# Layer 2's edge pass: one gather for each edge tile into a ring of 64 buffers, with slots and landing counts read from registers

## The chip, the core and the metric

The kernel runs on one core of one Trainium2 chip. The metric is the device time of one execution in microseconds (us). The engines are named as the profile names them: PE (TensorE; PEld is its weight load), DVE (VectorE), ACT (ScalarE), POOL (GpSimd) and SP (SyncE). Engines wait for each other through semaphores. A DMA that POOL issues with a list of row numbers (DMA_INDIRECT) is called a gather here.

## The reference

Four graph layers run one after the other on 6250 nodes with 256 features and 106250 edges that are sorted by destination. Each layer normalizes its input, applies relu, runs its own message passing and adds the result to x. Only layer 2 is changed:

```
h = jnp.maximum(_layernorm(x, axis=-1), 0.0)
x = x + _L2_gnn_ref(h, src, dst, edge_weight, w_nbr, w_own, bias)

h = x @ w_nbr                                  # inside _L2_gnn_ref, x is the h above
msgs = adj_vals[:, None] * h[edge_src]
agg = segment_sum(msgs, edge_dst, num_segments=x.shape[0])
return agg + x @ w_own + bias
```

Everything is float32.

## The kernel before

Nodes and edges are cut into tiles of 128: ET = 831 edge tiles, 49 node tiles with nodes in them (NT = 50 with padding). Since edges are sorted by destination, an edge tile touches one node tile or a few consecutive ones. The setup at the start of the kernel makes a list of **steps**: each step is a pair of one edge tile and one node tile, in order, and a step moves on either to the next edge tile or to the next node tile. That makes 831 + 49 - 1 = 879 pairs, padded to K = 880 steps. In the setup, `tk` is a step's edge tile and `nkc` its node tile. Both are found on DVE with one step per partition (128 x 7), and lists for later use are written to DRAM by SP (lines 971 to 974: five DMAs of 896 single numbers each) and read back where they are needed. POOL meanwhile gathers destination, source and weight of every step's edges (line 1017: `gdst`, `gsrc`, `gw`). From them come, for each step, the source node of its 128 edges (`srcI`, one column per step), the position of each edge's destination in the step's node tile (`relS`, out of range for edges that belong to another node tile) and the weight (`wS`).

Layer 2 has two stages.

The **node stage** (`node_stage(2, ...)`, lines 1718 to 1721) first finishes layer 1 (`Layer1End`): SP loads rows of x (`xr`, line 1670), DVE divides by the softmax sums (`prepare`, then `first`, line 1700, and `plus`, line 1705) and takes the statistics of each node tile (line 826). POOL turns the statistics of five tiles at a time into a scale and a shift (lines 767 to 780), ACT normalizes (line 800), PE turns the tile and multiplies it by `w_nbr`, and SP stores the product in `table[2]`. The turned tiles stay in `hT`.

The **edge pass** (`edge_sum`, line 597, called with 16 buffers) runs over the 880 steps, on four engines at once. All of it is unrolled except that node numbers come from registers:

- POOL gathers for step k the 128 source rows of `table[2]` (128 KB) into buffer G[k % 16] (line 623). From step 16 on it waits until step k - 16 has been multiplied (`s_m`).
- DVE builds the step's selection matrix `one` (line 632) in one of four buffers, and adds the product of step k - 3 to the node tile's sum in `acc` (line 639). Once every 16 steps it reads 16 node numbers into registers (line 182).
- PE waits for `one`, for the gather (`gathered`, one semaphore for each of the 16 buffers) and for a free bank, then multiplies (line 660). A multiplication of this float32 shape is two MATMUL records in the trace. Every 17 steps it also multiplies a node tile by `w_own` (lines 664 and 666, six records), which DVE adds (line 644).
- SP loads two weights at the start and has nothing else to do.

So an edge tile whose edges spread over two node tiles takes two steps and is gathered twice.

Of the kernel before, what the change touches and what calls it, by code (L numbers as in the profile page):

```python
# [34 lines left out]
SLOTS = 4  # L35


def build(nc, a, out):
# [65 lines left out]
    node_s = dram("step_slots", [3, KP], I32)  # L104
    wbig = dram("wbig", [D, 2 * D])
# [8 lines left out]
    with top:  # L114
# [482 lines left out]
        def edge_sum(u, rows, acc, hT, w_own, bias):  # L597

            with Stage() as se:
                G = [se.sb(f"G{j}", [P, D]) for j in range(u)]  # L600
# [16 lines left out]
                s_g = [se.sem(f"s_g{j}") for j in range(u)]  # L617
                with nc.Block() as block:
                    @block.gpsimd
                    def _(pool):  # L620
                        for k in range(K):
                            freed(pool, s_m, k - u + 1)
                            pool.indirect_dma_start(G[k % u][:, :], None, rows,  # L623
                                                    bass.IndirectOffsetOnAxis(ap=srcI[:, k:k + 1], axis=0)).then_inc(s_g[k % u], 16)
# [22 lines left out]
                    @block.sync  # L647
                    def _(sp):
                        sp.dma_start(w_sb[:, :, :], w_own.rearrange("(c p) n -> p c n", p=P)).then_inc(s_w, 16)
                        sp.dma_start(b_sb[:, :], bias.rearrange("(a n) -> a n", a=1)).then_inc(s_w, 16)  # L650

                    @block.tensor
                    def _(pe):
                        pe.wait_ge(s_w, 32)

                        def scatter(k, j):
# [229 lines left out]
        with Stage() as st0:  # L886
# [5 lines left out]
            with Stage() as st:  # L892
# [4 lines left out]
                with Stage() as sx:  # L897
# [11 lines left out]
                    slot = sx.sb("slot", [P, 3, KB], I32)  # L909
# [30 lines left out]
                    with nc.Block() as block:  # L940
                        @block.sync
                        def _(sp):
# [26 lines left out]
                            sp.wait_ge(s_nd, 1)  # L969
# [10 lines left out]
                            sp.wait_ge(s_ndd, 80)  # L980
# [49 lines left out]
                        def _(dve):  # L1030
# [28 lines left out]
                            link(nc.vector.tensor_scalar(slot[:, :, :], slot[:, :, :], SLOTS - 1, None, ALU.bitwise_and))  # L1059
                            nc.vector.tensor_copy(nki[:, :], nkc[:, :]).then_inc(s_nd, 1)  # L1060
# [590 lines left out]
        with Stage() as s12:  # L1651
# [6 lines left out]
            class Layer1End:  # L1658

                R, w = 20, None  # L1660

                def begin(self, st):
# [3 lines left out]
                    self.s_over, self.s_plus, self.s_den = st.sem("s_over"), st.sem("s_plus"), st.sem("s_den")  # L1666

                def load(self, sp, n):
                    freed(sp, self.s_plus, n - self.R + 1)
# [13 lines left out]
                def scalar(self, act, n):  # L1683
                    pass

                def weights(self, pe):
                    pass
# [28 lines left out]
            with Stage() as st2:  # L1716
                hT = st2.sb("hT2", [P, NT, D])
# [4 lines left out]
                edge_sum(U2, table[2], x_sb, hT, a["L2_gnn_w_own"], a["L2_gnn_bias"])  # L1722
# [356 lines left out]
```

## Time and profile before

| what | us |
|---|---|
| median of 3 runs (5768.24 to 5771.99) | 5768.85 |
| profiled execution: span from first to last instruction | 5764.7 |
| between span and median (start and end around it) | 4.15 |
| stretch 0 to 153: setup | 153 |
| stretch 2910 to 3000: node stage of layer 2 | 90 |
| stretch 3000 to 4105: edge pass of layer 2 | 1105 |

The page of the profile gives no time for the profiled execution other than its span, so the 4.15 us are taken as a constant. The stretches are cut by hand at the places where one stage's instructions end and the next one's begin. The granted clock of TensorE is given as a share of 2.4 GHz; 0.50 is 1.2 GHz. A unit that is busy most of a stretch need not be what sets its length: the rows below show for each engine what it waited for.

### The profile page before, as it was taken

To read this page: it belongs to the slowest core of one execution; us is meant where nothing else is said; L and a number is where in the kernel's file an instruction comes from. 1 tells how busy PE (TensorE), PEld (TensorE's weight loads), DVE (VectorE), ACT (ScalarE), POOL (GpSimd) and SP (SyncE) were. 2 spreads that over 40 slices of the span, in tenths; PEclk is the share of its full clock that TensorE was granted. 3 is DMA by queue.
4 is the path that set the end of the run, shared out by engine and by line. 5 is a ranking of instruction groups with operands and counts; after the bars stand their busy time and mean duration, and the time that the engine had idled before them with its cause. 6 is when DMAs were issued, how large, how long until landed. Compare 5 with 4: busy or idle time off the path is not lost. (4 is left out here: it accounts for less than half of the span.)

```text
span 5764.7 us, 74657 instructions
## 1 busy us (share of the span) xinstructions
PE 4268.5 (74%) x16531; PEld 2595.5 (45%) x16531; DVE 3914.0 (68%) x9327; ACT 2398.0 (42%) x6675; POOL 3740.8 (65%) x4356
## 2 busy tenths in 40 slices
PE   2789999999995665656667888887775666566688
PEld 1545555555573444444444444444433444344444
DVE  5589999999974555565555555555566766767653
ACT  2489999999952333333340000000013333333322
POOL 3477777777726777777747777777427777777300
PEclk9999999999997777777787776777787778787799
DMA  7463333333335555555433333333435555555331
GB/s 158 159 183 105 104 104 105 104 105 104 105 113 149 139 145 142 142 145 140 131 114 105 105 105 105 106 105 106 133 98 141 149 143 147 145 146 148 101 110 45
DMA packets 486586, 711.70 MB, mean 123 GB/s; under 512 B 215550, under 2 KB 325459, under 8 KB 485993
## 3 DMA queue, kind: packets, MB, share of 16 engines
q0 software_dynamic: 171200, 474.81, 29.8%
q1 hardware_dynamic: 308546, 225.56, 13.6%
q10 hardware_dynamic: 6416, 6.55, 0.3%
q8 instruction: 160, 2.62, 0.2%
q14 instruction: 264, 2.15, 0.1%
HBM read 626.15 MB, written 76.66 MB: 122 GB/s over the span
## 5 line engine op out<-in xcount | busy, mean ns | idle before, releaser
L273 POOL DMA_INDIRECT G<-table,srcI x1760 | 1674.6, 951 | 584.2 <-issue 498.1
L542 PE MATMUL pS<-G,one 128*128 128x260 f32 (+1 forms) x3520 | 1206.8, 482 | 193.2 <-DVE G L427 96.5
L1386 POOL DMA_INDIRECT G<-table,srcI x880 | 837.3, 951 | 339.2 <-ACT zt L1412 192.2
L475 ACT ACTIVATE acc<-pS x1760 | 691.1, 393 | 783.6 <-PE pS L542 536.2
L623 POOL DMA_INDIRECT G<-table,srcI x880 | 833.8, 948 | 282.4 <-issue 157.8
L1523 PE MATMUL pM<-zt,one 128*128 128x512 f32 x1760 | 916.8, 602 | 74.3 <-DVE zt L1469 73.5
L660 PE MATMUL pM<-G,one 128*128 128x256 f32 x1760 | 748.8, 546 | 222.2 <-DVE one L632 104.7
L1412 ACT ACTIVATE zt<-G,a4S 128x128 f32<-128x128 f32 x2640 | 855.6, 388 | 0.0
L542 PEld LDWEIGHTS pS<-G,one 128*128 128x128 f32 x3520 | 594.0, 212 | 264.4 <-issue 209.8
L660 PEld LDWEIGHTS pM<-G,one 128*128 128x128 f32 x1760 | 396.9, 259 | 563.5 <-DVE one L632 434.3
L1484 DVE TENSOR_TENSOR acc<-acc,pM 128x512 f32 x880 | 597.3, 679 | 52.6 <-PE pM L1523 52.6
L639 DVE TENSOR_TENSOR acc<-acc,pM 128x256 f32 x880 | 369.9, 420 | 321.0 <-PE pM L660 314.2
L427 DVE TENSOR_TENSOR G<-G,pX 128x256 f32<-128x256 f32 (+1 forms) x1320 | 582.3, 497 | 0.0
L800 ACT ACTIVATE y<-acc,shift,rstd 128x256 f32<-128x256 f32 x150 | 88.2, 589 | 1146.1 <-POOL shift L780 1139.8
L343 DVE TENSOR_REDUCE self_s<-pD 128x64 f32<-128x192 f32 (+1 forms) x138 | 47.1, 391 | 707.1 <-DMA G<-table,srcI 707.1
L1514 PE MATMUL pE<-w2s,hid 100*128 100x256 f32 x1760 | 525.6, 380 | 0.0
L1514 PEld LDWEIGHTS pE<-w2s,hid 100*128 100x128 f32 x1760 | 334.9, 190 | 421.1 <-issue 420.2
L1409 ACT ACTIVATE zt<-G,a4S 128x256 f32<-128x256 f32 x880 | 438.4, 498 | 57.1 <-DVE zt L1456 57.1
L1463 DVE TENSOR_TENSOR zt<-pE,zt 128x768 f32<-128x768 f32 x440 | 417.8, 949 | 7.1 <-PE pE L1514 7.1
L1523 PEld LDWEIGHTS pM<-zt,one 128*128 128x128 f32 x1760 | 314.9, 189 | 211.4 <-issue 169.8
L632 DVE TENSOR_SCALAR one<-iota,relS,wS 128x128 f32<-128x128 f32 x880 | 316.2, 360 | 62.2 <-PE pM L660 37.7
L531 PE MATMUL pD<-parts,oneT 128*128 x1760 | 284.8, 176 | 49.5 <-DVE oneT L330 35.0
(322 smaller groups left out, 5493.8 us busy)
## 6 DMA issues: line engine op xcount, KB each, us to landing
G<-table,srcI POOLq DMA_INDIRECT x3520, 2.8
relT<-step_rel SPq DMA_DIRECT2D x220, 256.0 KB
a10T<-step_a SPq DMA_DIRECT2D x660, 30.0 KB
far<-step_rec SPq DMA_DIRECT2D x224, 64.0 KB
table<-row SPq DMA_DIRECT2D x100, 128.0 KB, 1.7
acc<-zero SPq DMA_DIRECT2D x21, 512.0 KB, 4.5
step_a<-part SPq DMA_DIRECT2D x7, 960.0 KB
table<-row SPq DMA_DIRECT2D x50, 132.0 KB, 1.8
```

The lines of the kernel that those rows point to most:

```text
L273: pool.indirect_dma_start(G[:, par * C + j, 0:ROW], None, tab, bass.IndirectOffsetOnAxis(ap=srcI[:, k:k + 1], axis=0)).then_inc(s_g[par * ...
L427: ins = nc.vector.tensor_tensor(z, z, w.unsqueeze(3).broadcast_to([P, 2, 4, F]), ALU.mult)
L475: nc.scalar.activation(tile(whole, to[j]), sum_of(of[j]), ACT.Copy).then_inc(s_out, 1)
L542: nc.tensor.matmul(sum_of(of[j]), one[:, par * C + j, :], G[:, par * C + j, :], start=False, stop=True, skip_group_check=True).then_inc(s_ ...
L623: pool.indirect_dma_start(G[k % u][:, :], None, rows, bass.IndirectOffsetOnAxis(ap=srcI[:, k:k + 1], axis=0)).then_inc(s_g[k % u], 16)
L660: nc.tensor.matmul(pM[j % R][:, :], one[j % R][:, :], G[j][:, :], start=True, stop=True).then_inc(s_m, 1)
L1386: pool.indirect_dma_start(G[:, k % GS, :], None, table[0], bass.IndirectOffsetOnAxis(ap=srcI[:, k:k + 1], axis=0)).then_inc(s_g[k % GS], 16)
L1409: nc.scalar.activation(zt[:, zi:zi + 4, :], g, ACT.Copy, scale=a4S[:, 0, k:k + 1])
L1412: ins = nc.scalar.activation(zt[:, to, :], g[:, 0:m + 2:m + 1, :], ACT.Copy, scale=a4S[:, 1 + m, k:k + 1])
L1484: nc.vector.tensor_tensor(to, to, pM[k % 2][:, :], ALU.add).then_inc(s_acc, 1)
L1514: nc.tensor.matmul(pE[q % 2][:, s, :, :], hid[q % 2][:, s, :], w2s[:, :], start=True, stop=True).then_inc(s_e, 1)
L1523: nc.tensor.matmul(pM[k % 2][:, :], one[q % 2][:, s, :], z_of(q)[:, s, :, :], start=True, stop=True).then_inc(s_m, 1)
```

## The change

In the edge pass POOL gathers each of the 831 edge tiles once, in order, into a ring of 64 buffers (tile e into slot e % 64). Its source rows come from a new array `srcT` with one column per edge tile. Before the gather of tile e it waits for step e - 16 (`e - RING + 1 + SPREAD`, SPREAD is 48), which is enough since the last step of tile e - 64 is at most step e - 16. All gathers are counted in order by SP, which waits for each slot's semaphore and then raises `s_land` by one. PE reads, once every 16 steps, the landing count that each step needs and its slot from a list into registers (`stepT`), and each step waits on `s_land` with that register and takes its operand from the ring by the slot register. The diff, cut to its core:

```diff
-                G = [se.sb(f"G{j}", [P, D]) for j in range(u)]
+                G = se.sb("G", [P, RING, D])
+                stepT = se.sb("stepT", [1, 2, KP], I32)
...
                     def _(pool):
-                        for k in range(K):
-                            freed(pool, s_m, k - u + 1)
-                            pool.indirect_dma_start(G[k % u][:, :], None, rows,
-                                                    bass.IndirectOffsetOnAxis(ap=srcI[:, k:k + 1], axis=0)).then_inc(s_g[k % u], 16)
+                        for e in range(ET):
+                            freed(pool, s_m, e - RING + 1 + SPREAD)
+                            pool.indirect_dma_start(G[:, e % RING, :], None, rows,
+                                                    bass.IndirectOffsetOnAxis(ap=srcT[:, e:e + 1], axis=0)).then_inc(s_g[e % RING], 16)
...
+                        sp.dma_start(stepT[:, :, :], node_t.rearrange("(a q) k -> a q k", a=1)).then_inc(s_list, 16)
+                        for e in range(ET):
+                            sp.wait_ge(s_g[e % RING], e // RING * 16 + 16)
+                            sp.sem_inc(s_land, 1)
...
                         def scatter(k, j):
+                            if j == 0:
+                                entries(landed, 0, k, 1, ET)
+                                entries(slot, 1, k, 0, RING - 1)
                             pe.wait_ge(s_one, k + 1)
-                            gathered(pe, u, s_g, k, j)
+                            pe.reg_alu(tiles_in, pe.to_reg(landed[j]), 1, ALU.max)
+                            pe.wait_ge(s_land, tiles_in)
                             freed(pe, s_acc, added(k - R))
-                            nc.tensor.matmul(pM[j % R][:, :], one[j % R][:, :], G[j][:, :], start=True, stop=True).then_inc(s_m, 1)
+                            nc.tensor.matmul(pM[j % R][:, :], one[j % R][:, :], tile(G, slot[j]), start=True, stop=True).then_inc(s_m, 1)
```

The setup makes the two lists (landing count and slot of each step), and SP writes them with two more DMAs of 896 numbers, between the existing five and what is queued behind them:

```diff
+                            link(nc.vector.tensor_scalar(etile[:, 1, :], tk[:, :], 0.0, None, ALU.add))
+                            nc.vector.tensor_scalar(etile[:, 0, :], tk[:, :], 1.0, None, ALU.add).then_inc(s_nd, 1)
+                            nc.vector.tensor_scalar(etile[:, 1, :], etile[:, 1, :], RING - 1, None, ALU.bitwise_and).then_inc(s_nd, 1)
...
+                                for q in range(2):
+                                    sp.dma_start(node_t[q, :].rearrange("(b p) -> p b", p=P), etile[:, q, :]).then_inc(s_ndd, 16)
...
-                            sp.wait_ge(s_ndd, 80)
+                            sp.wait_ge(s_ndd, 112)
```

`srcT` is made at the start of layer 2's node stage: SP loads the edges' sources in seven DMAs of up to 64 KB, DVE turns them to float32 (two copies, behind a wait for all seven), PE transposes them (seven times) and ACT writes them to `srcT` as integers (two activations). Each of these stands ahead of the engine's first work on node tiles:

```diff
+                    if n == 0:
+                        for b in range(KB):
+                            many = self.tiles_of(b)
+                            sp.dma_start(self.srcR[0:many, b, :], src_pad[...].rearrange("(t p) -> t p", p=P)).then_inc(self.s_src, 16)
                     freed(sp, self.s_plus, n - self.R + 1)
...
+                    dve.wait_ge(self.s_src, 16 * KB)
+                    nc.vector.tensor_copy(self.srcF[:, 0:KB - 1, :], self.srcR[:, 0:KB - 1, :]).then_inc(self.s_sf, 1)
+                    last = self.tiles_of(KB - 1)
+                    nc.vector.tensor_copy(self.srcF[0:last, KB - 1, :], self.srcR[0:last, KB - 1, :]).then_inc(self.s_sf, 1)
...
+                        act.wait_ge(self.s_st, 1)
+                        nc.scalar.activation(srcT[:, 0:4 * P], self.pS[0][:, :], ACT.Copy)
+                        nc.scalar.activation(srcT[:, 4 * P:ET], self.pS[1][:, 0:ET - 4 * P], ACT.Copy)
...
+                    pe.wait_ge(self.s_sf, 2)
+                        ins = nc.tensor.transpose(self.pS[...], self.srcF[0:many, b, :], ident[0:many, 0:many])
```

On PE, at the start of the edge pass, the instructions stand like this before (17 multiplications, then one node tile's own product):

```order
L660 MATMUL pM_14<-G_14,one_14 128x256 x17
L664 MATMUL pO_14<-b_sb,ones 128x256
L666 MATMUL pO_14<-w_sb,hT_12 128x256 x2
L660 MATMUL pM_14<-G_14,one_14 128x256 x17
L664 MATMUL pO_14<-b_sb,ones 128x256
```

and like this in the changed kernel:

```order
L669 TENSOR_LOAD stepT x2
L679 REGISTER_ALU
L682 ISA
L682 MATMUL pM_14<-G,one_14 128x256
L679 REGISTER_ALU
L682 ISA
L682 MATMUL pM_14<-G,one_14 128x256
```

Each step has got two register instructions ahead of its multiplication, and two register loads stand ahead of each 16 steps.

On DVE, at the start of layer 2's node stage, where `den` holds the softmax sums, before:

```order
L1674 TENSOR_SCALAR den_13<-acc1_9 128x200
L1675 RECIPROCAL den_13<-den_13 128x200
L1700 TENSOR_TENSOR acc1_9<-acc1_9,den_13 128x256 x3
L1705 TENSOR_TENSOR acc1_9<-acc1_9,xr0_13 128x256
L1700 TENSOR_TENSOR acc1_9<-acc1_9,den_13 128x256
```

and now:

```order
L1711 TENSOR_SCALAR den_13<-acc1_9 128x200
L1712 RECIPROCAL den_13<-den_13 128x200
L1714 CAST srcF_13<-srcR_13 128x768
L1716 CAST srcF_13<-srcR_13 63x128
L1748 TENSOR_TENSOR acc1_9<-acc1_9,den_13 128x256 x3
L1753 TENSOR_TENSOR acc1_9<-acc1_9,xr0_13 128x256
```

The two copies of the sources came in between the reciprocal and the first node tile.

On SP, in the setup, where the lists of the steps are written, now:

```order
L993 DMA step_node_i<-nki 128x7x1
L994 DMA step_node_f<-nkc 128x7x1
L996 DMA step_slots<-slot 128x7x1 x3
L998 DMA step_tiles<-etile 128x7x1 x2
L1001 DMA wbig<-in_L_gnn_W_li 64x64
```

Before, the row of `step_tiles` is not there, and `wbig` follows directly on `step_slots`.

## Rows read from the trace of the kernel before

**Rows 1.** Edge pass, 2990 to 4110: line, engine, operation, count | busy, mean ns | idle before, releasers
```profile
L623 POOL DMA_INDIRECT G<-table,srcI x880 | 833.8, 948 | 282.4 <-issue 157.8 <-PE pM L660 110.0 <-ACTq L618 14.7
L660 PE MATMUL pM<-G,one 128*128 128x256 f32 x1760 | 748.8, 546 | 222.2 <-DVE one L632 104.7 <-issue 95.5 <-DMA G<-table,srcI 8.7
L639 DVE TENSOR_TENSOR acc<-acc,pM 128x256 f32 x880 | 369.9, 420 | 321.0 <-PE pM L660 314.2 <-issue 0.6
```

**Rows 2.** Timeline of POOL: start, us, instruction, [idle before <- releaser]
```profile
3000.26 1.10 POOL L623 DMA_INDIRECT G<-table,srcI  x1 [14.66 <-ACTq L618]
3003.02 0.95 POOL L623 DMA_INDIRECT G<-table,srcI  x1 [0.30 <-issue]
3004.27 0.95 POOL L623 DMA_INDIRECT G<-table,srcI  x1 [0.30 <-issue]
...
3499.93 0.94 POOL L623 DMA_INDIRECT G<-table,srcI  x1 [0.30 <-PE pM L660]
3501.18 0.94 POOL L623 DMA_INDIRECT G<-table,srcI  x1 [0.30 <-issue]
...
4100.87 0.94 POOL L623 DMA_INDIRECT G<-table,srcI  x1 [0.30 <-issue]
```

**Rows 3.** Landing of line 623's gathers, from issue
```profile
DMA to landing us min/median/max: 2.7/2.8/4.5
```

**Rows 4.** Stretches: bounds, length, busy (count) by engine, PEclk, DMA share, GB/s
```profile
3000.00:4105.00 1105.00, 886.44 (x2059) 476.18 (x2060) 622.05 (x1809) 0.00 (x0) 833.82 (x880) 0.70 0.36 105
3512.88:3519.70 6.82, 6.82 (x15) 4.62 (x16) 2.64 (x8) 0.00 (x0) 5.21 (x6) 0.50 0.36 112
3157.89:3164.72 6.83, 4.06 (x15) 2.05 (x13) 5.29 (x17) 0.00 (x0) 5.00 (x7) 1.00 0.31 99
```

**Rows 5.** PE's register loads in layer 1's pass: duration ns min/median/max
```profile
L248 PEldq TENSOR_LOAD <-lists x220: 1101/1105/1126, 1812.8 to 5422.8; - x110
```

**Rows 6.** Timeline of PE in layer 1's pass, register-addressed; two register loads before the last
```profile
2315.28 0.17 PE L549 MATMUL pS<-nought 128*128 128x1 bf16 x1
2315.31 0.17 PE L531 MATMUL pD<-parts,oneT 128*128 x1
2315.33 0.69 PE L542 MATMUL pS<-G,one 128*128 128x260 f32 x2
2315.85 0.17 PE L549 MATMUL pS<-nought 128*128 128x1 bf16 x1
2315.88 0.17 PE L531 MATMUL pD<-parts,oneT 128*128 x1
2317.72 0.78 PE L542 MATMUL pS<-G,one 128*128 128x260 f32 x2 [1.67 <-issue]
```

**Rows 7.** Timelines of SP, DVE and ACT at the start of layer 2's node stage
```profile
2909.91 8.67 SPq L1670 DMA_DIRECT2D xr<-x  x18
...
2910.26 1.40 DVE L1675 RECIPROCAL den<-den 128x200 f32<-128x200 f32 x1
2911.70 1.10 DVE L1700 TENSOR_TENSOR acc<-acc,den 128x256 f32<-128x256 f32 x3
...
2927.51 1.09 ACT L800 ACTIVATE y<-acc,shift,rstd 128x256 f32<-128x256 f32 x2 [18.50 <-POOL shift L780]
```

**Rows 8.** Landing of line 1670's loads, from issue
```profile
DMA to landing us min/median/max: 2.1/2.5/4.5
```

**Rows 9.** Timelines of SP and DVE in the setup
```profile
36.53 2.43 SPq L971 DMA_DIRECT2D step_node_i<-nki  x1
...
66.92 0.25 SPq L981 DMA_DIRECT2D nodeR<-step_node_i  x1
...
67.34 0.86 DVE L1063 CAST dstK<-gdst 128x896 f32<-128x896 int32 x1 [38.76 <-DMA gdst<-dst_pad,tki]
68.24 1.46 DVE L1065 TENSOR_SCALAR relK<-dstK,base 128x128 f32<-128x128 f32 x7
```

**Rows 10.** Setup's gathers, line 1017
```profile
DMA to landing us min/median/max: 3.7/18.8/23.0
```

**Rows 11.** DMA packets from 30 to 70 us: queue, count, MB, share of 16 engines
```profile
q1 hardware_dynamic: 9629, 1.23, 70.2%
q0 software_dynamic: 581, 1.23, 45.0%
```

More of the change, by code:

```diff
@@ L35 @@
 SLOTS = 4
+RING = 64
 def build(nc, a, out):
@@ L104, in build @@
     node_s = dram("step_slots", [3, KP], I32)
+    node_t = dram("step_tiles", [2, KP], I32)
     wbig = dram("wbig", [D, 2 * D])
@@ L595, in _, with edge_sum @@
                         over_chunks(pe, chunk)
-        def edge_sum(u, rows, acc, hT, w_own, bias):
+        def edge_sum(u, rows, acc, hT, srcT, w_own, bias):
             with Stage() as se:
-                G = [se.sb(f"G{j}", [P, D]) for j in range(u)]
+                G = se.sb("G", [P, RING, D])
+                stepT = se.sb("stepT", [1, 2, KP], I32)
                 R = 4
@@ L616, in edge_sum @@
                 s_one, s_m, s_acc = (se.sem(n) for n in ("s_one", "s_m", "s_acc"))
-                s_g = [se.sem(f"s_g{j}") for j in range(u)]
+                s_land, s_list = se.sem("s_land"), se.sem("s_list")
+                s_g = [se.sem(f"s_g{j}") for j in range(RING)]
+                SPREAD = (N - 1) // P
                 with nc.Block() as block:
@@ L654, in _, with entries @@
                         pe.wait_ge(s_w, 32)
+                        pe.wait_ge(s_list, 16)
+                        landed, slot = {}, {}
+                        tiles_in = pe.alloc_register("tiles_in")
+                        def entries(of, q, k, low, high):
+                            _, values = nc.values_load_multi_w_load_instructions(
+                                stepT[0:1, q, k:k + 16], engines=[pe.engine], min_val=low, max_val=high,
+                                skip_runtime_bounds_check_because="the setup counts a step's edge tile among the edge tiles")
+                            of.update(enumerate(values))
                         def scatter(k, j):
+                            if j == 0:
+                                entries(landed, 0, k, 1, ET)
+                                entries(slot, 1, k, 0, RING - 1)
                             pe.wait_ge(s_one, k + 1)
-                            gathered(pe, u, s_g, k, j)
+                            pe.reg_alu(tiles_in, pe.to_reg(landed[j]), 1, ALU.max)
+                            pe.wait_ge(s_land, tiles_in)
                             freed(pe, s_acc, added(k - R))
-                            nc.tensor.matmul(pM[j % R][:, :], one[j % R][:, :], G[j][:, :], start=True, stop=True).then_inc(s_m, 1)
+                            nc.tensor.matmul(pM[j % R][:, :], one[j % R][:, :], tile(G, slot[j]), start=True, stop=True).then_inc(s_m, 1)
                             n = own_at(k)
@@ L1660, in build, with tiles_of @@
                 R, w = 20, None
+                def tiles_of(self, b):
+                    return min(P, ET - b * P)
                 def begin(self, st):
@@ L1666, in begin @@
                     self.s_over, self.s_plus, self.s_den = st.sem("s_over"), st.sem("s_plus"), st.sem("s_den")
+                    self.srcR, self.srcF = st.sb("srcR", [P, KB, P], I32), st.sb("srcF", [P, KB, P])
+                    self.pS = [st.ps(f"pS{j}", [P, 512]) for j in range(2)]
+                    self.s_src, self.s_sf, self.s_st = st.sem("s_src"), st.sem("s_sf"), st.sem("s_srct")
                 def load(self, sp, n):
+                    if n == 0:
+                        for b in range(KB):
+                            many = self.tiles_of(b)
+                            sp.dma_start(self.srcR[0:many, b, :], src_pad[b * P * P:(b * P + many) * P].rearrange("(t p) -> t p", p=P)).then_inc(self.s_src, 16)
                     freed(sp, self.s_plus, n - self.R + 1)
@@ L1683, in scalar @@
                 def scalar(self, act, n):
-                    pass
+                    if n == 0:
+                        act.wait_ge(self.s_st, 1)
+                        nc.scalar.activation(srcT[:, 0:4 * P], self.pS[0][:, :], ACT.Copy)
+                        nc.scalar.activation(srcT[:, 4 * P:ET], self.pS[1][:, 0:ET - 4 * P], ACT.Copy)
                 def weights(self, pe):
-                    pass
+                    pe.wait_ge(self.s_sf, 2)
+                    for b in range(KB):
+                        many = self.tiles_of(b)
+                        ins = nc.tensor.transpose(self.pS[b // 4][:, b % 4 * P:b % 4 * P + many], self.srcF[0:many, b, :], ident[0:many, 0:many])
+                    ins.then_inc(self.s_st, 1)
                 def tensor(self, pe, n):
@@ L1716, in build @@
             with Stage() as st2:
-                hT = st2.sb("hT2", [P, NT, D])
+                hT, srcT = st2.sb("hT2", [P, NT, D]), st2.sb("srcT", [P, ET], I32)
                 node_stage(2, x_sb, rstd, shift, [D],
@@ L1721, in build @@
                            turn_on_act=True)
[L1722 removed]
+                edge_sum(U2, table[2], x_sb, hT, srcT, a["L2_gnn_w_own"], a["L2_gnn_bias"])
             F3 = D // H3
```

4 lines of the change are left out of this document (2 added, 2 removed).

## The prediction

> **What bounds the kernel now.** I looked first at the edge pass by lines [rows 1]. PE has the most busy time, and its idle time and DVE's point at each other: PE is said to wait for `one` of DVE, DVE for the product of PE. Two engines that wait for each other in turn are usually both held by a third. POOL's row shows it: 880 gathers of 0.948 us, and of its 282 us idle 158 end in "issue" (it waited for nothing), 110 in PE. The timeline of POOL settles what these 110 are [rows 2]. The first 16 gathers wait for no buffer, and from the third on they start 1.25 us apart (3003.02 to 3004.27): 0.95 us of work and 0.30 us before the next. In the middle of the pass, with a wait on PE in front, the distance is the same, 3499.93 to 3501.18, with the same 0.30 us idle, whether the row names PE or nothing. From the first to the last gather it is 4100.87 - 3000.26 = 1100.61 us for 879 distances, **1.252 us each**. So POOL never really waits for a buffer: it issues gathers as fast as it can, and the pass of 1105 us is 880 times its pace plus a tail of some 5 us. PE then takes each gather as it lands, 2.8 us after its issue [rows 3]; the DVE named in PE's idle time had mostly been done long before.
>
> Is there room on PE for a faster pace? Its granted clock is 0.70 on average in the pass [rows 4], a mixture of both levels. At 1.2 GHz and busy throughout it did 15 MATMUL records in 6.82 us, 0.455 us each; with 2060 records in the pass (1760 of the steps, 300 of the own products), 2.34 for a step, that is 1.064 us for a step. At 2.4 GHz it did as many records while busy 4.06 of 6.83 us. So even at the low level throughout PE would need 880 x 1.064 = 936 us.
>
> **What the change removes.** 880 - 831 = 49 gathers. Each is worth one distance of POOL, since POOL sets the length: 49 x 1.252 = **61.4 us less**, which leaves 1041 us for 831 gathers. The new wait of POOL is for step e - 16, in steps the same distance as before at the start of the pass and up to 48 tiles further at its end, so it can't bind where the old one did not. Behind it on POOL is nothing but gathers.
>
> **What it adds in the pass.** PE gets 2 register loads before each 16 steps and 2 register instructions in each step. A register load takes 1.105 us [rows 5]. What a pair leaves open on PE is shown by layer 1's pass: 1.67 us idle between two multiplications, with nothing else to wait for [rows 6]. 55 pairs x 1.67 = 92 us. The per-step instructions have their nearest row there too: three register-addressed multiplications in each round of 0.57 us (2315.31 to 2315.88 between two L531 rows) without any idle time between them; I take them as hidden behind the multiplication before. PE at the low clock throughout then needs 936 + 92 = 1028 us, less than POOL's 1041, so all of this costs nothing at the end. If that cover were gone (a faster POOL), the 92 us would count. The list `stepT` lands while PE waits for its first gather anyway, and POOL needs no step of PE for 16 x 1.25 = 20 us. The landing now goes through SP, one hop more: its engine has nothing else queued, and only the last one counts. No row shows such a hop; between 0 and the 0.30 us that POOL needs from one instruction to the next [rows 2] I take 0.3.
>
> **What it adds in the node stage.** SP issues seven loads before the 18 of `xr`, and 18 took 8.67 us, 0.48 each [rows 7]. The seventh is issued at 2909.91 + 6 x 0.48 = 2912.8 and lands 2.5 us later (2.1 to 4.5) [rows 8], at 2915.3. DVE waits for it behind the reciprocal, with all of the stage's DVE work queued behind that wait. Two copies follow: 768 columns, at most the 0.86 us of the 896-column cast, and 128 columns, a seventh of 1.46 us [rows 9]: 1.1 us. DVE's first division then starts at 2916.4 rather than at 2911.70 [rows 7]: 4.7 us late. It is fully on the path, since ACT had been idle for 18.5 us until POOL's first shift, which follows from DVE's first five statistics, and ACT then works through the tiles. The first `xr`, 7 x 0.48 = 3.4 us later, is there by 2915.8. The transposes of PE and the two activations lie in ACT's 18.5 us. **+4.7 us**; at least 1.1 (the copies alone), at most 6.7 (landing in 4.5).
>
> **What it adds in the setup.** Two more DMAs of 896 single numbers. The five of now are issued from 36.53 and awaited at 66.92 [rows 9]: 30.4 us, 6.1 for one. DVE sits idle for 38.8 us until `gdst` has landed at 67.34, and POOL's gathers that normally land in 2.8 us take 18.8 here [rows 10]: between 30 and 70 us SP's queue has 9629 packets in the 16 engines, the gathers' 581 [rows 11]. All later setup follows from that DVE work. If the gathers are delayed by all of the two additional DMAs, it costs 12.2 us; if they pass them, 0. Nothing excludes either end, so I take the middle, **+6.1 us**. DVE's three more instructions fall into its idle 38.8 us.
>
>
> **The sum.** -61.4 + 0.3 + 4.7 + 6.1 = -50.3 us. Against the profiled execution: 5764.7 - 50.3 = 5714.4 us of span, and with the 4.15 us around it **5718.5 us**.
>
> **Rivals.**
>
> A. *PE is already the pace*, and POOL merely keeps step. Then fewer gathers save nothing and only the additions remain: 5768.85 + 11.1 = 5780. For it: PE is busy 886 of 1105 us, and 110 us of POOL's idle time name PE. Against: POOL's distances are the same in the first 16 gathers, which wait for nobody.
>
> B. *PE becomes the pace and the kernel slower.* The register instructions of a step wait for `one` and for the landing, and could start only when the step before is off the engine; that puts their whole time into each step. Nearest row for it: 0.30 us between POOL's instructions. PE at the low clock: 880 x (1.064 + 0.30) + 92 = 1292 us, 251 more than POOL; total 5718.5 + 251 = 5970. It decides against the kernel before from (1101 - 11 - 1028) / 880 = 0.07 us exposed in each step. For it: PE's clock is already at its low level for more than half of the pass (0.70), and pauses every 16 steps are new. Against: in layer 1's pass three such instructions a round leave no gap [rows 6]. On the clock, the page "TensorE: Matmul & The Clock Gate" (section "Loop structure matters more than you think") holds that a DMA wait between multiplications leaves PE cold; the trace agrees, with 0.70 in a pass where PE waits for landings.
>
> C. *PE is a little late:* 0.04 us exposed per step is 35 us, 1028 + 35 = 1063, 22 more than POOL: 5741. Still faster.
>
> D. *The new writes of the setup cost nothing,* because the 16 engines take the gathers' few packets (581) between the many of the other queue (9629) [rows 11]. The term of 6.1 us falls away: 5712. For it: gathers and lists are in flight at once and each has its own queue. Against: the gathers land after 18.8 us there and after 2.8 elsewhere [rows 3, 10], so they don't get through unhindered. The page "DMA: Bandwidth & Descriptors" of the Trainium skill (section "SWDGE vs HWDGE vs iDMA") speaks for D: an engine serves the queues of both kinds in turn, round robin. These landings don't look like equal turns.
>
> **How the numbers follow.** Forecast 0.69, D 0.15, A 0.04, B 0.05, C 0.05, 0.02 for what I haven't thought of. The bounds of the terms give -61.4 + 1.1 = -60.3, 5708.5, and -61.4 + 0.3 + 6.7 + 12.2 = -42.2, 5726.7; for the smaller forms of C I go up by another 10. Range **5708 to 5737**. A measurement of this kernel tells 0.2% (11.5 us) from no change: faster means under 5757.3, slower over 5780.4. Faster: forecast, D, C and some of the rest, 0.90; A lies at the upper limit of "same", so half of it goes there and half to slower: same 0.03, slower 0.07.
>
> **What would show it.** In the trace of the changed kernel: 831 gathers still 1.25 us apart with 0.30 us idle, and an edge pass of 1044 us. If POOL's gaps grow beyond 0.30 and name PE, it is B or C. PE's clock at or above 0.70, and 1.6 us pauses before every 16th step that don't reach POOL. DVE's first division in the node stage some 4.7 us after the reciprocal, and ACT's first normalization behind it by as much. In the setup DVE's `dstK` at 73 rather than at 67. The prediction is wrong if the distance of gathers changes with their destination in one large ring, or if the register waits cost PE more than 0.07 us a step.

## The result, and the profile after

The changed kernel takes **5713.05 us** (median of 4 runs, 5711.67 to 5723.99), the kernel before 5770.42 beside it (5768.24 to 5775.09): a ratio of 0.9905, 95% interval 0.9894 to 0.9917. It is faster by 57 us; the forecast was 5718.5, its range 5708 to 5737.

The lengths of the stages (us; from one stage's first instruction on POOL to the next one's, or to the first gather of a pass) show where it comes from. `after` is the profile of the timed kernel, with a span of 5722.2, and `again` a second profile of the same kernel, with a span of 5715.3.

| | before | after | again |
|---|---|---|---|
| layer 1: node stage | 145.0 | 152.0 | 146.5 |
| layer 2: node stage | 90.3 | 96.8 | 96.9 |
| layer 2: first gather to layer 3's first instruction | 1110.2 | 1050.5 | 1049.9 |
| layer 3: node stage | 184.5 | 184.4 | 186.1 |
| setup: start of DVE's `dstK` | 67.3 | 67.9 | 65.9 |

Layer 1 is not changed: its 152.0 us are those of one execution (141.4 to 147.9 in all other profiles of this study), and stages whose code is the same differ by 3 to 7 us between profiles. The change itself is two rows: about 60 us less in the pass and 6.5 more in the node stage.

The pass after, by lines (line, engine, operation, count | busy us, mean ns of one | idle before, releasers); they answer to [rows 1]:

```profile
L628 POOL DMA_INDIRECT G<-table,srcT x831 | 789.7, 950 | 269.5 <-PE pM L682 126.8 <-issue 126.2 <-ACTq L623 16.5
L682 PE MATMUL pM<-G,one 128*128 x1760 | 662.5, 506 | 269.8 <-SPq L659 234.8 <-DVE one L637 20.1 <-DVE acc L644 9.2
L644 DVE TENSOR_TENSOR acc<-acc,pM 128x256 f32 x880 | 370.5, 421 | 285.1 <-PE pM L682 279.8 <-issue 0.9
```

POOL still says that half its idle time is PE's. Its timeline (start, us, instruction, idle before) says again that it is not, as [rows 2] did:

```profile
3018.70 0.95 POOL L628 DMA_INDIRECT G<-table,srcT  x1 [0.30 <-issue]
3019.95 0.95 POOL L628 DMA_INDIRECT G<-table,srcT  x1 [0.30 <-issue]
...
3499.31 0.95 POOL L628 DMA_INDIRECT G<-table,srcT  x1 [0.30 <-PE pM L682]
3500.56 0.94 POOL L628 DMA_INDIRECT G<-table,srcT  x1 [0.30 <-PE pM L682]
...
4056.52 0.95 POOL L628 DMA_INDIRECT G<-table,srcT  x1 [0.30 <-issue]
```

The same 0.30 us with either name. From the first gather at 3014.68 to the last are 830 distances of 1.255 us. What has changed is PE's row: it now waits for SP's line 659, that is for landings, under a name that tells the truth where [rows 1] named DVE. PE's timeline, with a pair of register loads ahead of the row at 3512.43, and the row of the stretch (length, busy of PE, PEld, DVE, ACT and POOL, granted clock, DMA share, GB/s):

```profile
3509.75 0.69 PE L682 MATMUL pM<-G,one 128*128 x2 [0.57 <-SPq L659]
3512.43 1.80 PE L682 MATMUL pM<-G,one 128*128 x6 [1.98 <-SPq L659]
3514.76 0.69 PE L682 MATMUL pM<-G,one 128*128 x2 [0.53 <-SPq L659]
...
3518.50 3.77 PE L682 MATMUL pM<-G,one 128*128 x8 [1.81 <-SPq L659]
```
```profile
3019.00:4062.00 1043.00, 781.65 (x2060) 449.02 (x2060) 619.26 (x1805) 0.00 (x0) 786.33 (x828) 0.78 0.36 105
```

After the pause of 1.98 us PE does three steps at once (six records) that had landed meanwhile, and waits for landings again. The pause of 1.81 us has no load in it: SP counted no landing between 3515.84 and 3518.35. The granted clock is 0.78 of 2.4 GHz; it was 0.70 in [rows 4].

The start of layer 2's node stage on SP, DVE, POOL and ACT (against [rows 7]):

```profile
2917.88 3.29 SPq L1705 DMA_DIRECT2D srcR<-src_pad  x7
2921.21 8.74 SPq L1707 DMA_DIRECT2D xr<-x  x18
...
2918.23 1.40 DVE L1712 RECIPROCAL den<-den 128x200 f32<-128x200 f32 x1
2922.61 0.56 DVE L1714 CAST srcF<-srcR 128x768 f32<-128x768 int32 x1 [2.98 <-DMA srcR<-src_pad]
2923.09 0.21 DVE L1716 CAST srcF<-srcR 63x128 f32<-63x128 int32 x1
2923.22 1.08 DVE L1748 TENSOR_TENSOR acc<-acc,den 128x256 f32<-128x256 f32 x3
...
2942.57 1.09 ACT L822 ACTIVATE y<-acc,shift,rstd 128x256 f32<-128x256 f32 x2 [6.14 <-POOL shift L802]
```

DVE's first division comes 5.3 us after the stage's start at 2917.89 (1.8 before), so 3.55 us late. But ACT's first normalization comes 24.7 us after the start, and it was 17.6: 7.1 us late. Another 3.5 us must have been lost between the two, on POOL.

The setup, on SP and DVE (against [rows 9]):

```profile
41.57 8.79 SPq L998 DMA_DIRECT2D step_tiles<-etile  x2
...
76.30 0.25 SPq L1005 DMA_DIRECT2D nodeR<-step_node_i  x1
...
67.91 0.63 DVE L1090 CAST dstK<-gdst 128x896 f32<-128x896 int32 x1 [38.91 <-DMA gdst<-dst_pad,tki]
```

SP has its lists 9.4 us later (76.30, 66.92 before), and DVE's `dstK` has not moved.

### The profile page after: what moved, and what is told of

Its sections match the earlier page's. It is cut to its first block and busy times, and to the rows that moved or that the text cites. A ratio compares the mean times of both kernels' runs of the same rounds, so it can differ in the third digit from the quotient of the medians.

```text
span 5722.2 us, 77338 instructions
## 1 busy us (share of the span) xinstructions
PE 4170.4 (73%) x16538; PEld 2574.1 (45%) x16538; DVE 3916.1 (68%) x9332; ACT 2399.7 (42%) x6677; POOL 3708.9 (65%) x4307
## 5 line engine op out<-in xcount | busy, mean ns | idle before, releaser
L275 POOL DMA_INDIRECT G<-table,srcI x1760 | 1677.0, 953 | 585.6 <-issue 499.8
L1413 POOL DMA_INDIRECT G<-table,srcI x880 | 839.4, 954 | 337.9 <-ACT zt L1439 186.5
L628 POOL DMA_INDIRECT G<-table,srcT x831 | 789.7, 950 | 269.5 <-PE pM L682 126.8
L682 PE MATMUL pM<-G,one 128*128 x1760 | 662.5, 506 | 269.8 <-SPq L659 234.8
L682 PEld LDWEIGHTS pM<-G,one 128*128 128x128 f32 x1760 | 379.3, 241 | 545.4 <-issue 498.6
```

The lines of the kernel that those rows point to most:

```text
L275: pool.indirect_dma_start(G[:, par * C + j, 0:ROW], None, tab, bass.IndirectOffsetOnAxis(ap=srcI[:, k:k + 1], axis=0)).then_inc(s_g[par * ...
L628: pool.indirect_dma_start(G[:, e % RING, :], None, rows, bass.IndirectOffsetOnAxis(ap=srcT[:, e:e + 1], axis=0)).then_inc(s_g[e % RING], 16)
L682: nc.tensor.matmul(pM[j % R][:, :], one[j % R][:, :], tile(G, slot[j]), start=True, stop=True).then_inc(s_m, 1)
L1413: pool.indirect_dma_start(G[:, k % GS, :], None, table[0], bass.IndirectOffsetOnAxis(ap=srcI[:, k:k + 1], axis=0)).then_inc(s_g[k % GS], 16)
```

## Experiments

The theory: POOL's issuing of gathers sets the pass, so 49 gathers fewer are the gain; the node stage pays for the sources' preparation, the setup for its writes. The rivals: PE or the register waits set the pass; the setup's writes are free. After the first four kernels a third question was left: where the node stage's other 3.5 us are.

**The changed kernel again.** No edit.

> The changed kernel once more. Its profiled execution was 8.0 us late already where layer 2's node stage begins (2917.89 against 2909.92), 7.0 of it in layer 1's node stage, whose code the change doesn't touch; it took 5723.99 us, the other three 5711.67 to 5713.72. Theory: the 7 us belong to that one execution. Then this profile has layer 1's node stage at 145 us as before, and the median is 5711 to 5715. Rival: something of the change (two more small writes, a larger program) delays layer 1's node stage in every execution; then 152 us again, and the three faster runs gained more elsewhere than the terms of the sum say.

Measured: 5712.41 us against 5765.08, ratio 0.9906 (0.9889 to 0.9922), with the stages of the table above.

**The 49 gathers put back.** They are read by nobody and spread over the pass:

```diff
+                            if (e + 1) * EXTRA // ET > e * EXTRA // ET:
+                                x = e * EXTRA // ET
+                                if x >= 4:
+                                    pool.wait_ge(s_spare[x % 4], x // 4 * 16)
+                                pool.indirect_dma_start(spare[:, x % 4, :], None, rows, ...srcT[:, e:e + 1]...)
...
```

> The changed kernel with 49 more gathers on POOL, spread evenly over the pass, into four spare buffers that nobody reads. Theory (POOL's pace sets the pass): 49 x 1.255 = 61.5 us more than the changed kernel, about 5774, and the pass at 1105 us again. Rival (PE is the pace, or the gain comes from the deeper ring): the time stays within 5 us of the changed kernel, since PE and DVE do the same work and have the same ring.

Measured: 5771.05 us, ratio to before 1.0011 (1.0001 to 1.0020). Layer 2's pass takes 1110.25 us, and took 1110.20 before the change. The timeline of POOL shows an extra gather (line 637) in its row, as dear as any:

```profile
3502.18 0.95 POOL L631 DMA_INDIRECT G<-table,srcT  x1 [0.30 <-issue]
3503.43 0.95 POOL L637 DMA_INDIRECT spare<-table,srcT  x1 [0.30 <-issue]
3504.68 0.95 POOL L631 DMA_INDIRECT G<-table,srcT  x1 [0.30 <-PE pM L693]
```

With the ring, the registers and SP's counting all in place, 880 gathers give back the whole gain: the number of gathers is what the pass is worth, and nothing else that the change brings in counts in it. The 6 us above the kernel before fit the node stage, which takes 97.8 us here.

**Half the gathers.** Only even edge tiles are gathered; a step of an odd tile multiplies the rows of the tile before it:

```diff
-                        for e in range(ET):
+                        for e in range(0, ET, 2):
...
```

> The changed kernel with only every second edge tile gathered; odd tiles use the rows of the tile before, so layer 2's sums are not the reference's. POOL then needs 416 x 1.255 = 522 us and no longer sets the pace; what is left is the pace of PE and DVE with all register loads and waits in place. Theory: well under POOL's 1043 us, between DVE's busy 620 us and some 850, with PE's clock above 0.78, since PE is never held by landings. Rival (PE's register work nearly binds, at the low clock): about 1028 us.

Measured: 5388.81 us in one run; the pass takes 733.8 us, 0.83 a step, register loads and waits in it. The lines of the pass:

```profile
L682 PE MATMUL pM<-G,one 128*128 x1756 | 534.8, 440 | 104.1 <-DVE one L637 49.5 <-DVE acc L644 34.6 <-SPq L659 16.7
L628 POOL DMA_INDIRECT G<-table,srcT x411 | 390.6, 950 | 280.8 <-PE pM L682 244.4 <-issue 36.3
```

and a stretch of it (columns as above):

```profile
3050.00:3700.00 650.00, 556.51 (x1856) 345.56 (x1854) 534.87 (x1625) 0.00 (x0) 362.26 (x382) 0.91 0.27 78
```

Now POOL really waits for PE (244 us beside half as many gathers, where it was 127), and PE hardly for landings (16.7 us, 234.8 above). That is how the rows look when PE and DVE set the pace: 0.83 us a step, where POOL allows 1050 / 880 = 1.19. So PE had over 0.3 us of room in each step. The granted clock is 0.91 here, 0.78 in the changed kernel.

**Register lists read twice.** This was to double the loads:

```diff
                                 entries(slot, 1, k, 0, RING - 1)
+                                entries(landed, 0, k, 1, ET)
+                                entries(slot, 1, k, 0, RING - 1)
```

> The changed kernel, with both register lists read twice: four register loads for each 16 steps of the pass on TensorE instead of two, 110 more of 1.67 us with the wait around each, 184 us more of TensorE's sequencer. Theory (POOL's 831 gathers set the pace, TensorE waits some 0.3 us of each 1.25): nothing changes, 5712.4 within 3 us, because TensorE's own pace, 0.83 us a step with the loads in, grows by 0.21 us a step to 1.04 and stays under POOL's 1.19. Rival (a load stands on the path, since the ring is short of work ahead when TensorE reads its registers): 55 times up to 3.34 us, at most 184 us, 5896.

Measured: 5714.21 us, ratio 0.9904 (0.9887 to 0.9920). It says nothing on the loads, since the trace has as many as the changed kernel:

```profile
L669 PEldq TENSOR_LOAD <-stepT x110: 1099/1104/1124, 3005.3 to 4029.2; - x110
```

Of the two readings, one of which nobody uses, only one is in the program that ran. So this run is the changed kernel a third time, and the price of a load where it is not covered was not measured; that it is covered here follows from `half`, which has all of them in its 0.83 us.

**Eight writes more in the setup of the kernel before.**

```diff
+                                for q in range(8):
+                                    sp.dma_start(node_t[q, :].rearrange("(b p) -> p b", p=P), slot[:, q % 3, :]).then_inc(s_ndd, 16)
...
-                            sp.wait_ge(s_ndd, 80)
+                            sp.wait_ge(s_ndd, 208)
```

> The kernel before, with eight more writes of 896 four-byte numbers behind the three slot writes of the setup (the changed kernel adds two). The forecast's middle, 3.05 us a write taken off the gathers that dstK waits for, gives dstK at 67.3 + 24.4 = 91.7 us and a time of 5789; its upper end, 6.1 us a write, dstK at 116 us. The rival that the DMA engines take the gathers' packets between the writes' gives dstK at 64 to 68 us, SP's wait for the writes some 35 us later than before's 66.9 (4.7 us each, as two of them moved it from 66.9 to 76.3), and, as the wait for the lists then ends past 100 us, a time of 5765 if nothing needs the lists by then, more if it does.

Measured: 5773.55 us in one run, against 5771.5 (5765.29 to 5779.38). SP and DVE in the setup, and POOL's first instruction of the first node stage behind it:

```profile
43.57 42.55 SPq L977 DMA_DIRECT2D step_extra<-slot  x8
...
108.93 0.24 SPq L984 DMA_DIRECT2D nodeR<-step_node_i  x1
...
110.81 21.94 SPq L991 DMA_DIRECT2D x_in<-in_x  x1
...
68.17 0.63 DVE L1066 CAST dstK<-gdst 128x896 f32<-128x896 int32 x1 [39.73 <-DMA gdst<-dst_pad,tki]
...
160.44 0.10 POOL L763 MEMSET expo<- 128x5 f32 x1 [31.80 <-POOLq L87]
```

Eight writes move SP by 42 us, 5.3 a write, and `dstK` by less than 1. For `dstK` the writes are slow in their own queue only. They stand there in place of `wbig`, which now comes behind them: between 30 and 70 us SP's queue has 10840 packets, and had 9629. What follows on `dstK` is not free of them, though one run's time can't show it. The first node stage starts at 160.44 us, in the kernel before at 153.33:

```profile
72.82 15.60 SPq L988 DMA_DIRECT2D x_in<-in_x  x1
...
153.33 0.10 POOL L762 MEMSET expo<- 128x5 f32 x1 [28.64 <-POOLq L87]
```

From `dstK` to that start it is 92.3 us with eight writes, and 85.1 to 86.4 in all other profiles, 85.7 with the two of the changed kernel. So two writes cost nothing there, and eight some 6 us in this one profile, late in the setup. The load of `x_in`, which SP issues 38 us later than before, then lies beside POOL's later gathers; that it is what delays them was not tried. The page "DMA: Bandwidth & Descriptors" of the Trainium skill (section "SWDGE vs HWDGE vs iDMA") has the engines serve the two kinds of queue in turn; eight more writes that leave the landing of the gathers for `dstK` where it was agree with that.

**The preparation of the sources alone**, in the kernel before: the loads, casts, transposes and copies of the node stage, with lists and pass as they were.

```diff
+                    dve.wait_ge(self.s_src, 16 * KB)
+                    nc.vector.tensor_copy(self.srcF[:, 0:KB - 1, :], self.srcR[:, 0:KB - 1, :]).then_inc(self.s_sf, 1)
...
```

> The kernel before, with one part of the change alone: layer 2's node stage also prepares srcT (7 loads of the sources ahead of the xr loads, two DVE casts, 7 transposes, two ACT copies), which nobody reads; the lists of the setup and the pass with 880 gathers are those of before. Theory (the node stage pays all that `again` showed there): the stage from its first POOL instruction to the first gather of the pass is 96.8 us instead of 90.3, and the whole is 6.5 us slower than before, 5771.6 against 5765. The first division stands 5.3 us after the stage's start and the first normalization 24.6 us. Rival (part of it comes from the lists that the setup now makes, or from what precedes the stage): the stage stays under 94 us. Setup and both neighbouring passes as in before (dstK near 67 us).

Measured: 5779.48 us (5770.32 to 5786.05) against 5771.5, ratio 1.0012 (1.0003 to 1.0022). The stage takes 96.95 us, the first division comes at 5.6 and the first normalization at 24.9. All that the node stage pays is paid by this part.

**The preparation later.** In the changed kernel, the seven loads go behind the first eight of `xr`, and DVE's casts behind its first tiles:

```diff
                 def load(self, sp, n):
-                    if n == 0:
+                    if n == 8:
...
                 def vector(self, dve, n):
+                    if n == 5:
+                        dve.wait_ge(self.s_src, 16 * KB)
+                        nc.vector.tensor_copy(self.srcF[:, 0:KB - 1, :], ...)
...
```

> The changed kernel, with the seven loads of the sources issued behind the first eight loads of xr instead of ahead of them, and DVE's two copies behind its first five statistics instead of ahead of its first division. Theory: the additions in layer 2's node stage (6.4 us in the profile) all come from DVE's late start, which POOL's first shift and ACT follow; moved, they lie in the 9 us that POOL needs for its first shift. Stage back to 90 to 92 us, 4 to 6.5 us less than the changed kernel in total. Rival: the wait for the sources only moves to the second group of statistics, or ACT's activations come too late for its first normalization; then the stage stays at 95 to 97 us.

Measured: 5706.2 us, ratio 0.9893 (0.9877 to 0.9910); the same kernel once more 5709.08, 0.9898 (0.9882 to 0.9915):

> The kernel of `late` once more, beside the one above on the same chip: 0.9893 of before's time, node stage 92.0 us, chain 12.7 us.

The first division is back at 1.78 us. The stage takes 92.0 and 93.0 us rather than 90.3, and the first normalization stands at 21.7 and 21.5 us, still 4 us late. So the waiting for loads is cured, the other loss not. It lies in POOL's first chain of 14 small operations, which make the scale and shift of five tiles. In the kernel before (start, us, instruction; the last row is DVE's statistics):

```profile
2918.94 0.57 POOL L767 TENSOR_TENSOR mean<-bn 128x5 f32<-128x5 f32 x1 [8.92 <-DVE bn L826]
2919.59 0.20 POOL L768 TENSOR_TENSOR dif<-bn 128x5 f32<-128x5 f32 x1
2919.87 0.64 POOL L769 TENSOR_TENSOR ve<-bn 128x5 f32<-128x5 f32 x1
2920.58 0.20 POOL L770 TENSOR_TENSOR dif<-dif 128x5 f32<-128x5 f32 x1
...
2920.36 0.42 DVE L826 BATCH_NORM_STATS2 bn<-acc 128x6 f32<-128x256 f32 x1
```

and in the changed kernel (profile `after`, the last row again DVE's):

```profile
2930.46 0.57 POOL L789 TENSOR_TENSOR mean<-bn 128x5 f32<-128x5 f32 x1 [12.46 <-DVE bn L848]
2931.10 0.92 POOL L790 TENSOR_TENSOR dif<-bn 128x5 f32<-128x5 f32 x1
2932.10 0.91 POOL L791 TENSOR_TENSOR ve<-bn 128x5 f32<-128x5 f32 x1
2933.09 0.92 POOL L792 TENSOR_TENSOR dif<-dif 128x5 f32<-128x5 f32 x1
...
2931.88 0.41 DVE L848 BATCH_NORM_STATS2 bn<-acc 128x6 f32<-128x256 f32 x1
```

DVE works beside it in rounds of three operations (divide, add, statistics) of 1.00 us in both kernels. POOL gets two operations into a round before, and one now: 8.5 us for the chain, then 12.1. The chain has not merely shifted against DVE's rounds. In both kernels a long operation ends 0.14 us after the statistics begin (2920.50 after 2920.36, 2932.02 after 2931.88), and the next one starts 0.08 us later, at 2920.58 and 2932.10; before, it takes 0.20 us, and now 0.91. Once DVE's row of rounds is over, at about 2941.6 in `after`, an operation takes 0.20 us. Three more kernels looked for the cause.

**Addresses alone.** The kernel before with three tiles that nobody uses, which puts the small tiles of the stage exactly where they are in the changed kernel:

```diff
-                hT = st2.sb("hT2", [P, NT, D])
+                hT, _ = st2.sb("hT2", [P, NT, D]), st2.sb("srcT", [P, ET], I32)
...
+                    st.sb("srcR", [P, KB, P], I32), st.sb("srcF", [P, KB, P])
```

> The kernel before, with three tiles more allocated in layer 2's node stage (the places of srcT, srcR and srcF) that nothing writes or reads: no instruction is added, but den, bn, mean, dif, ve, xr and y lie at the addresses that they have in the changed kernel, 3.3 to 10.5 KB higher in each partition. Theory 1 (addresses): POOL's first chain of 14 operations takes 12.0 us as in the changed kernel, instead of 8.5, and the first normalization comes 21.1 us after the stage's start instead of 17.6; the whole is 3.5 us slower, 5768.5 against 5765. Theory 2 (it is the added work: PE, ACT or DMAs beside the chain): the chain keeps 8.5 us, and the whole stays at 5765.

Measured: the chain takes 8.54 us, the first normalization comes at 17.6, 5773.71 us in one run against 5771.5. Not the addresses.

**Casts alone, and additions in their place.** Two DVE operations in the kernel before, at the place where `late` has its casts:

```diff
+                    if n == 5:
+                        nc.vector.tensor_copy(self.srcF[:, 0:KB - 1, :], srcI[:, 0:(KB - 1) * P]...)
+                        nc.vector.tensor_copy(self.srcF[0:63, KB - 1, :], srcI[0:63, (KB - 1) * P:KB * P])
...
```

> The kernel before with two DVE casts of the same sizes at the place where `late` has them (128x768 and 63x128, from the sources in srcI to a tile that nobody reads), and nothing else. Theory (the casts on DVE are enough): POOL's first chain takes 12.0 to 12.7 us instead of 8.5, the first normalization comes some 4 us later, and the whole is some 2 to 5 us slower than before. Rival (it takes the transposes, copies or loads as well): the chain keeps 8.5 us, and the stage grows by at most the casts' 0.6 us.

Measured: 5774.79 us in one run against 5768.34 (5765.6 to 5772.44). The chain takes 12.67 us, and POOL has one operation in a round:

```profile
2923.76 1.16 POOL L767 TENSOR_TENSOR mean<-bn 128x5 f32<-128x5 f32 x1 [8.93 <-DVE bn L826]
2925.00 0.92 POOL L768 TENSOR_TENSOR dif<-bn 128x5 f32<-128x5 f32 x1
2926.00 0.91 POOL L769 TENSOR_TENSOR ve<-bn 128x5 f32<-128x5 f32 x1
2926.99 0.92 POOL L770 TENSOR_TENSOR dif<-dif 128x5 f32<-128x5 f32 x1
```

Then the same kernel with two f32 additions of 128x256 instead of the casts:

> As `casts_only`, with two f32 additions of 128x256 (relS + relS, the form of the additions around them, 0.42 us each, into the same unread tile) in place of the two casts. Theory 1 (any two operations more in DVE's row of three shift it against POOL's chain): the chain takes 12.0 to 12.7 us, and the first normalization comes 21.5 to 21.7 us after the stage's start. Theory 2 (what changes the chain is particular to the casts, their kind or their size): the chain keeps 8.5 us, and the first normalization comes 17.6 to 18.4 us after the start.

Measured: 5769.41 us beside 5769.71. The chain takes 9.20 us; but for a longer first operation it runs as in the kernel before:

```profile
2921.80 1.23 POOL L767 TENSOR_TENSOR mean<-bn 128x5 f32<-128x5 f32 x1 [8.92 <-DVE bn L826]
2923.11 0.20 POOL L768 TENSOR_TENSOR dif<-bn 128x5 f32<-128x5 f32 x1
2923.39 0.63 POOL L769 TENSOR_TENSOR ve<-bn 128x5 f32<-128x5 f32 x1
2924.10 0.19 POOL L770 TENSOR_TENSOR dif<-dif 128x5 f32<-128x5 f32 x1
```

So it is something of these two casts, their kind or their size, and not that two more operations are there.

**The casts on ACT.** `late` with the casts taken from DVE:

```diff
                 def scalar(self, act, n):
                     if n == 0:
+                        act.wait_ge(self.s_src, 16 * KB)
+                        nc.scalar.activation(self.srcF[:, 0:KB - 1, :], self.srcR[:, 0:KB - 1, :], ACT.Copy).then_inc(self.s_sf, 1)
...
```

> The kernel of `late` with the two casts of the sources on ACT, which waits for its first normalization there, instead of DVE; DVE's instructions in this node stage are then those of before, the transposes, the copies to srcT and the loads stay. Theory (DVE's casts between its divisions and additions change how POOL's chain is let in): POOL's first chain of 14 operations takes 8.5 us as in before, against 12.1 to 12.7 in every kernel so far that casts on DVE; the first normalization comes 17.6 us after the stage's start, the stage takes 88.4 to 90.3 us instead of `late`'s 92.0, and the whole is 1.7 to 3.6 us faster than `late`. Rival (the transposes, the copies or the loads beside the chain do it): the chain keeps 12.7 us and nothing is gained.

Measured: 5702.49 us against 5768.34, ratio 0.9884 (0.9868 to 0.9901), the fastest kernel here and 6.6 us under `late` beside it (5709.08). The chain takes 8.53 us, the stage 90.26, what it took before the change. The stage gives 2.8 of the 6.6 us (93.0 in `late` beside it), inside the 1.7 to 3.6 that were expected; where the rest comes from is not shown. ACT in that stage:

```profile
2922.34 0.84 ACT L1723 ACTIVATE srcF<-srcR 128x768 f32<-128x768 int32 x1 [9.78 <-DMA srcR<-src_pad]
...
2930.48 0.60 ACT L1727 ACTIVATE srcT<-pS 128x512 int32<-128x512 f32 x1 [7.09 <-PE pS L1734]
2930.97 0.43 ACT L1728 ACTIVATE srcT<-pS 128x319 int32<-128x319 f32 x1
2931.29 1.09 ACT L822 ACTIVATE y<-acc,shift,rstd 128x256 f32<-128x256 f32 x2
```

Its copies end just as the first shift arrives. The preparation of `srcT` now lies wholly beside other work.

## Why the prediction was right, and where it was off

**The bound.** Right. POOL's distance and its 0.30 us are the same in both kernels, `ring880` gives the gain back with the gathers alone, and `half` shows how rows look when POOL is not the bound. Nor is the distance a matter of landing: the setup's gathers, which land after 18.8 us [rows 10], start 1.25 us apart as well (38.09, 39.35 and 40.59 us in the kernel before).

**The gain in the pass.** Forecast: -61.4 + 0.3. Measured from the first gather to layer 3's first instruction: 1110.2 - 1050.5 = 59.7 us less. The first to the last gather was 1100.61 us and is 4056.52 - 3014.68 = 1041.84, 58.8 less. 49 distances of 1.252 make 61.4; 2.6 are lost because the distance is now 1.2552 instead of 1.2521 us (830 x 0.0031). That difference is not shown to be the change's, since 880 gathers took 1.2537 in `moved`, which has the pass of before. The tail from the last gather to layer 3 is 0.9 us shorter (8.69, 9.59 before); the hop through SP, taken as 0.3, can't be seen in it.

**PE's additions.** Hidden, as forecast. The 92 us for 55 pairs of loads were well sized. A load takes 1.102 us. In `half`, PE's idle time ahead of its first multiplication behind a pair comes to 91 us over the 54 pairs behind the first one (0.3 to 2.1 us each), in the changed kernel to 74. The reason that was given, PE at 1.2 GHz throughout needs 1028 us, made the margin look like 13 us; `half` shows that PE and DVE can do the pass in 734. The clock was not at that level when PE had to be fast: it was 0.91 in `half`. The chances given to rivals B and C went to a margin that was in fact wide. A is refuted by `ring880` and by the gain itself.

**The node stage.** Forecast 4.7 late at the first division, and ACT behind it by as much; measured 3.55 and 7.1, and 6.5 us on the stage. Two steps failed and partly cancelled. The casts were sized by an 896-column cast of the setup (0.86 us), and took 0.56 and 0.21; the seventh load landed earlier. And "ACT's first normalization behind it by as much" took POOL's chain as fixed, where it grew from 8.5 to 12.1 us. `src_only`, `casts_only` and `act_casts` show that the casts on DVE make it so. The stage varies, too: 88.4, 88.5 and 90.3 us in three profiles of the same node stage as before, 95.4 to 97.8 in six of the changed one. So the cost lies between 5 and 9.4.

**The setup.** Forecast +6.1 with ends at 0 and 12.2; it is 0, rival D. The step that failed is the middle between two ends. Its 6.1 us for a write, 30.4 / 5, also holds the four DMAs to `wbig` that SP issues from 42.80 us on; the two new writes took 8.79 us together. A view for choosing was there: POOL's timeline has the seven gathers that `dstK` waits for issued by 45.3 us in the kernel before, and SP issues the two new writes between 41.6 and 50.4 in `after`, behind most of them. That this is why they are free is argued, not shown. Their 18.8 us of landing are not the writes' doing by number: eight writes more, in place of `wbig`, did not move them (18.8 in `writes8` too). What they are due to was not tried.

**The sum.** -59.7 + 6.5 + 0 = -53.2, which gives 5764.7 - 53.2 + 4.15 = 5715.7 us against the measured medians of 5713.05, 5712.41 and 5714.21. These lie 57.4, 52.7 and 57.3 us under the kernel before beside them, so in two of the three some 4 us are in none of the terms. The forecast's 5718.5 was high by the setup's 6.1, less the 1.8 that the node stage and the 1.4 that the pass cost more. That it came so near is in part luck: its errors have opposite signs.

## What to carry to other kernels

If an engine's instructions start at one distance, with the same idle time whether the profile names a releaser or not, count its instructions: each one less is worth one distance, and putting them back unread is the proof. Preparing a list for a pass costs what it delays in the stage before; put it behind that stage's first work, and on the engine that is idle there. Between two bounds of a cost in a queue, look which transfer was issued first before taking the middle.

## What the runs showed of the hardware

Two casts from int32 to float32 on DVE (128x768 and 63x128, 0.75 us together) slow POOL's small operations in DVE's rounds afterwards: 0.92 us each, one in a round of three DVE operations, where without them two fit, of 0.20 and 0.64. Two additions in the same place don't. That POOL is held up by DVE's divisions and additions at all, and let in near its statistics, fits a rule of the Trainium skill: the page "SBUF — State Buffer" (section "SBUF: two separate sides") says that a DVE operation with two inputs in SBUF and a GpSimd operation that reads SBUF exclude each other for a whole instruction, and of the three operations in a round the statistics alone have one input. The rows agree: in `after` the operations of 0.92 us end at 2932.02, 2933.01 and 2934.01, one round of 1.00 us apart, and in `late` one ends at 2918.41, 0.13 us after DVE's statistics began at 2918.28. Why the casts, long over, take away the second place in a round, no run shows; that stays open.

Eight writes of 896 single numbers on SP's queue took 5.3 us each and left gathers from POOL's queue, in flight at the same time, where they were (`dstK` at 68.2 us, 67.3 before). The first node stage began 92.3 us behind `dstK`, in the other profiles 85.1 to 86.4.

TensorE's granted clock in the pass was 0.71 in two more profiles of the pass of before (`moved`, `src_only`), 0.74 in `ring880`, which has its pace and the changed kernel's instructions, 0.78 in the changed kernel and 0.91 in `half`. In the changed kernel PE pauses up to 2 us for its register loads and then does several steps at once (above); whether that raises the clock was not tried.
